# Expert turns: inner products and activations moved in front of the next queries' statistics, the two square roots made neighbours

### Which function is being tuned?

```python
q = (hidden_states @ Wq.T + bq).reshape(b, s, H, QD)            # H = 8, QD = 128
mu = jnp.mean(q, axis=-1, keepdims=True)
var = jnp.mean((q - mu) ** 2, axis=-1, keepdims=True)
q = (q - mu) / jnp.sqrt(var + 1e-05) * ln_g + ln_b              # first square root
q0, q1 = (q[..., :HALF], q[..., HALF:])
s0 = jnp.einsum('bshq,eq->bshe', _l2norm(q0), _l2norm(keys0))   # second square root, in the norms
s1 = jnp.einsum('bshq,eq->bshe', _l2norm(q1), _l2norm(keys1))
sc0, ix0 = jax.lax.top_k(s0, K)                                 # K = 16 of 128
sc1, ix1 = jax.lax.top_k(s1, K)
cs = (sc0[..., :, None] + sc1[..., None, :]).reshape(b, s, H, K * K)
fs, pos = jax.lax.top_k(cs, K)
w = jax.nn.softmax(fs, axis=-1)
inner = jnp.einsum('bsd,bshkd->bshk', hidden_states, down)      # down, up: rows of the chosen experts
act = jax.nn.gelu(inner, approximate=False)
out = jnp.einsum('bshk,bshko->bso', act * w, up)
```

### Which lines change?

On TensorE and on ScalarE, `inner(g)` now comes in front of `statistics(g + 2)`; on ScalarE it also comes in front of the first four one-hots. TensorE waits ahead of it for the last query to have left PSUM. On ScalarE the root in `statistics` and the one in `deviations` then have no Gelu between them. VectorE's and GpSimd's lists are as before.

```diff
@@ TensorE, turn(g) @@
                     queries(g + 2, range(2, H))
-                    statistics(g + 2)
+                if more:
+                    pe.wait_ge(S_["q_out"], 3 * H * (g + 3) + 6)
                 inner(g)
                 if more:
+                    statistics(g + 2)
                     deviations(g + 2)
                     scores(g + 2)
                 scatter(g, last)
@@ ScalarE, turn(g) @@
                     queries(g + 2, range(2, H))
+                    inner(g)
                     onehots(g, 0, EARLY)
                     statistics(g + 2)
-                    inner(g)
                     deviations(g + 2)
                     scores(g + 2, g)
```

### What does the profiler show before the change?

The page is one execution under the profiler, slowest core; times in us unless marked ns, Lnnn a source line. Parts: engine busy times, 40 slices in busy tenths (PEclk is TensorE's granted clock), DMA queues, the critical chain, the costliest instruction groups (busy, mean ns, idle before and its releaser), DMA issues.

```text
span 1612.3 us, 52027 instructions
## 1 busy us (share of the span) xinstructions
PE 1295.9 (80%) x19515; PEld 1049.9 (65%) x19515; DVE 1383.1 (86%) x5976; ACT 1085.3 (67%) x1662; POOL 557.6 (35%) x836
## 2 busy tenths in 40 slices
PE   3956799999999998115877888888888888888655
PEld 2634699999999998102445665765765765765544
DVE  5575599999999997787599999999999999999844
ACT  1765699888898884233437668668668668668531
POOL 0010000000000000700256676676666666666550
PEclk9965799999999999555657787787787786886767
DMA  7989312121211210411000000000000000000000
GB/s 184 162 197 254 115 62 74 47 90 46 86 50 46 90 47 18 128 49 51 1 1 1 15 6 12 16 10 7 16 15 2 16 15 2 16 15 1 15 14 8
DMA packets 36357, 80.62 MB, mean 50 GB/s; under 512 B 7515, under 2 KB 26510, under 8 KB 35981
## 3 DMA queue, kind: packets, MB, share of 16 engines
q1 hardware_dynamic: 27544, 53.27, 9.5%
q0 software_dynamic: 3744, 22.14, 7.2%
q10 hardware_dynamic: 4820, 1.85, 0.5%
HBM read 85.22 MB, written 13.95 MB: 62 GB/s over the span
## 4 chain that ended last, share of the span: by engine, by line
PE 27%; DVE 9%; ACT 7%; issue 5%; POOL 4%; POOLq 0%; DMA 0%; ACTq 0%; DVEq 0%
PE f_psb L1266 6%; PE f_psb L1256 6%; PE f_psz L72 5%; PE f_pss L1169 3%; PE f_psz L1195 2%; DVE f_oa L1557 2%; PE f_psb L1218 2%; PE f_psq L72 2%; POOL f_ob L1686 1%; ACT f_qT L1317 1%; POOL f_ql L1608 1%; DVE f_wob L1535 1%; ACT f_qh L1317 1%; ACT acts L1417 1%; ACT f_qq L1317 1%
## 5 line engine op out<-in xcount | busy, mean ns | idle before, releaser
L528 ACT ACTIVATE g_amask<-yT,g_nv 128x1664 fp8e4<-128x1664 f32 x256 | 407.4, 1669 | 50.3 <-PE g_acc L606 41.1
L606 PE MATMUL g_acc<-g_xo,g_amask 128*128 128x132 f16 (+1 forms) x3584 | 216.4, 216 | 3.0 <-DVE g_amask L577 2.8
L606 PEld LDWEIGHTS g_acc<-g_xo,g_amask 128*128 128x128 fp8e4 x3584 | 203.8, 96 | 3.4 <-DVE g_amask L577 3.0
L606 PE MATMUL g_acc<-g_xo,adjT 128*128 128x66 f16 x4576 | 168.3, 193 | 7.9 <-DMA g_nv<-negv 7.9
L698 POOL TENSOR_SCALAR r_flag<-adjd 128x208 f32<-128x208 f32 x1 | 0.9, 935 | 494.9 <-POOLq L503 494.9
L561 DVE TENSOR_SCALAR g_dmask<-yT,g_nv 128x1664 fp8e4<-128x1664 f32 x160 | 166.1, 1080 | 0.0
L606 PEld LDWEIGHTS g_acc<-g_xo,adjT 128*128 128x128 fp8e4 x4576 | 151.3, 97 | 8.6 <-DMA g_nv<-negv 8.6
L577 DVE SCALAR_TENSOR_TENSOR g_amask<-g_amask,adjT 128x832 uint32<-128x832 uint32 x128 | 130.4, 1019 | 12.1 <-ACT g_amask L528 11.9
L606 PE MATMUL g_acc<-g_xo,g_dmask 128*128 128x132 f16 (+1 forms) x2176 | 134.9, 206 | 0.0
L606 PEld LDWEIGHTS g_acc<-g_xo,g_dmask 128*128 128x128 fp8e4 x2176 | 127.2, 96 | 0.0
L1256 PE MATMUL f_psb<-f_wob,f_oa 92*128 92x32 f16 x1664 | 90.6, 188 | 43.1 <-DVE f_oa L1557 43.1
(11 more groups left out here) (265 smaller groups left out, 3316.5 us busy)
## 6 DMA issues: line engine op xcount, KB each, us to landing
yT<-in_adj POOLq DMA_DIRECT2D x25, 831.8 KB, 10.5
g_xo<-scratch_x SPq DMA_DIRECT2D x16, 858.0 KB, 5.9
yT<-scratch_u SPq DMA_DIRECT2D x16, 832.0 KB, 4.5
f_x<-scratch_x SPq DMA_DIRECT2D x26, 128.0 KB, 2.1
out<-f_x SPq DMA_DIRECT2D x25, 128.0 KB, 1.8
scratch_x<-wqT SPq DMA_DIRECT2D x6, 429.0 KB, 12.6
p_xs<-in_x SPq DMA_DIRECT2D x3, 768.0 KB, 7.8
r_xs<-in_x SPq DMA_DIRECT2D x3, 768.0 KB, 7.2
```

Of the source, the lines that this page charges most:

```text
L528: ins = s_.activation(buf[n][:, c, :], ub[s], ACT.Sign, bias=nv[s][:, UNIT * j + c:UNIT * j + c + 1], scale=-1.0, saturate=False)
L606: return t_.matmul(acc[s][:, b, at:at + cols], weights, moving, start=first, stop=False, skip_group_check=True)
```

### How fast was the old version?

| | |
|---|---|
| median of 3 runs | 1612.19 us (1610.46 to 1616.8) |
| profiled execution | 1614.1 us, span 1612.3 us |
| busy in the span | PE 1295.9 us, DVE 1383.1 us, ACT 1085.3 us, POOL 557.6 us |
| ACT copies the statistics (L1321) at | 1106.7, 1166.6, 1226.2, 1286.0, 1345.7 us: a turn each 59.5 to 59.9 us |
| 1085 to 1145 us | DVE busy 57.07, PE 54.34, ACT 44.15, POOL 38.07 us; PE clock 0.72 |
| 1145 to 1205 us | DVE busy 58.11, PE 51.13, ACT 43.99, POOL 42.06 us; PE clock 0.86 |
| early one-hots on ACT (L1340, L1344) | eight passes, 1160.80 to 1166.57 us |
| low product on POOL (L1686) | 7.94 us from 1164.42 us |

### What was expected?

VectorE was taken to set the pace, about 57.6 us busy in a turn of 59.7. Of the root's 6.4 us delay, 5.4 us x 11 turns = 59 us remained, giving 1671 us, range 1640 to 1692.

### What happened to the run time?

New time over old: 1.0249, so slower.

The changed kernel took 1649.02 us (median; 1645.83 to 1655.86), the kernel before 1611.33 us beside it. The ratio is 1.0249 (95% interval 1.0215 to 1.0283): 2.5% slower, 38 us. The forecast was 1671 us, slower.

The account below looks back on a forecast made before the run.

Parts of the forecast that it names:

- the late root eats GpSimd's slack: On GpSimd: the square root, taken 4 us after it was ready, would now come 6.4 us later, past that slack.
- the saved table load brings nothing: On ScalarE: the removed load of 1.28 us per turn falls where ScalarE would now wait for GpSimd anyway.
- the root comes 6.4 us later: On ScalarE: behind inner products, Gelu and early one-hots, the root is ready at about 1178.7 against 1172.3 taken before.
- the delay reaches the scatter through GpSimd's candidate sums and VectorE's one-hots: After the root: preparation, sums, VectorE's second selection, its one-hots and the scatter follow in a row, carrying the 6.4 us delay.
- The forecast's chain: Root, GpSimd's preparation and candidate sums, VectorE's second selection and one-hots, then the scatter, in a row; 6.4 us later.
- part is given back in turns of low clock, and 5.4 us a turn remain: VectorE's 2 us of other waits and low-clock turns, scores only some 4.5 us later, leave 5.4 us x 11 turns.

### Why was the prediction right, and where it missed?

**The main cause.** The change puts TensorE's inner products and ScalarE's Gelu ahead of the next queries' statistics, and ahead of the first square root, that of the deviations ("the root"). It costs 38 us (1649 against 1611) for two reasons, and each has a run.

First, the root waits on ScalarE behind all Gelu and four one-hots. GpSimd takes it 14.6 or 16.2 us after the last query has left PSUM, where it was 11.4 or 12.0 (a kernel shows two kinds of turn), and the scaled deviations, the scores and the scatter follow it. With two of the four one-hots (2.9 us) put behind the root, the kernel took 1626.0 us, against 1653.1 us with the same split of the work and the root left late.

Second, the scores now find TensorE at half clock every time. The statistics (matmuls with 3 and 2 columns) stand in front of them, and TensorE waits between the two. The granted clock falls to 0.50 in the statistics or right behind them and stays there through every score stretch (15.1 us), where before every second one ran at full clock (11.5 us). With 22 products that nobody reads added in the wait, the scores ran at 1.00 and the kernel took 1629.4 us, the root as late as ever.

The two shares (23 us against the changed kernel, 20 us) overlap, so they are not to be added: with the clock restored the scatter waits for VectorE's one-hots, 2.45 us and more in each turn. The series also differ by some 3 us in the kernel before (1611 and 1608 us); against the kernel beside each, the losses are 38, 21 and 18 us. Open is what keeps the clock down: the statistics or the wait behind them. The early root cut TensorE's wait from 4.65 to 2.6 us, and the clock stayed at 0.50.

**That the kernel gets slower, because the late root eats GpSimd's slack: right.** The forecast had seen GpSimd take the root 4 us after it was ready, because it was busy with its low product. That slack is used up: GpSimd now waits 3.06 us for the root, and TensorE 4.65 us for the scaled deviations that GpSimd makes from it.

**That the saved table load brings nothing: right.** ScalarE waits 2.65 us for GpSimd's factors just where the load went. Two loads more at that place left the kernel at 1650.6 us. The Trainium skill, ScalarE: Activation LUTs, section What ACT_TABLE_LOAD costs, gives about 1.28 us for the load and about 1.38 us for a drain with each switch. The load agrees with every row (1.28 us). The drain does not show in these rows: the copy ends at 1185.95, the load starts at 1185.96, ends at 1187.24, and the root starts at 1187.26. The measurement decides.

**That the root comes 6.4 us later: mis-sized.** It was taken 3.2 us later in one kind of turn and 4.2 in the other. The forecast took 2.0 us for one of the four rounds of inner products, a quarter of the 8.13 us that they had taken before, but that stretch held waits for Gelu and a clock of 0.50 from 1165.95 to 1171.30 us. In the changed kernel's turn from 1173 us all four took 5.73 us. The forecast also let the Gelu table load start when the first round was done; it started at once, at 1173.01, while ScalarE waited for the products. And it slipped in its own sum: its terms end the last round near 1168.8, not 1169.5. So the last Gelu ended 7.2 us after the last query in the fast kind of turn, not 10.

**That the delay reaches the scatter through GpSimd's candidate sums and VectorE's one-hots: wrong for this kernel.** VectorE's wait for the sums did grow (0.70 to 3.83 us), but the one-hots are ready 31.1 us after the last query and the scatter starts at 33.2, held by scores at half clock. With the sums put ahead of GpSimd's preparation, VectorE never waited for them and the kernel took 1679.3 us, 30 us more than the changed one. The forecast's chain takes over only with the clock restored.

**That part is given back in turns of low clock, and 5.4 us a turn remain: too large, and its reason half right.** The turn grew by 3.6 to 3.85 us. In the half-clock turns before, the scores had bound the scatter already (32.8 us), so those turns lost only 0.4 to 2 us at the scatter; the forecast saw that they would lose less, but put it at some 4.5 us. It took the alternation of the clock as given, and the change ended it: the former full-clock turns lost 5.3 us at the scatter and more.

**How much was luck.** The time fell inside the range of 1640 to 1692 us, 22 us under its middle estimate, because two errors worked against each other: a delay put in too large, and a loss of clock not foreseen. The run with the clock restored shows what the late root costs without that loss: 1629.4 us, below the range.

### What carries over to other kernels?

Before moving a small step for the sake of a table load, look at whether ScalarE waits at the place where the load stands in the new order; if it does, the load is free, and the order should be chosen by who waits for the small step's result. TensorE's work should be ordered with the clock in view: here 22 unread products in idle time, ahead of the scores that held up the scatter, made the changed kernel 20 us faster. A wait on the busiest engine does not prove that it sets the pace; ask what the next common step (here the scatter) waits for. And where a kernel alternates between two kinds of turn, compare them kind by kind.

### What did the runs show of the hardware?

The half clock persisted under a busy TensorE. In the changed kernel the scores kept TensorE busy for 17.86 of 18.00 us at a clock of 0.50 all through. Where the 22 unread products (4.85 us) had been put ahead of them, the clock was 1.00 at the start of the scores: it rose 0.8 us behind the products in one kind of turn, and while they ran in the other. The same scores then ran at 0.98 to 1.00. A fill of 26 such products, 16 of them between the statistics' parts and 10 behind, did not have that effect: the clock fell in the statistics and was 0.50 through the scores.

The Trainium skill, TensorE: Matmul & The Clock Gate, Part 1, says that "the default state is throttled, and activity releases the throttle". The fill behind the statistics agrees with that; the scores of the changed kernel, busy for 18 us and at 0.50 to their end, do not. What sets them apart from the unread products was not tried.
